# A decoder layer on one core: the cyclic plan of side work gives way to a list schedule of all jobs, and the expert weights get a ring of eight buffers

## What was changed

A table of durations for every kind of job and a table of what each job needs replace the cyclic plan. When the kernel is built, a list scheduler places all jobs of all four batches, the scan steps among them and the DMA issues of SyncE too, on one time line: each engine takes the ready job that is due first; on VectorE side work goes ahead of the loop as long as a budget of 1.25 us per step lasts. Jobs of VectorE that are listed as sharing the port, and all jobs of GpSimd, are not placed at the same time. The result is again a fixed order per engine, now with no phase that belongs to one batch. The PSUM banks of the side work are given out by the same scheduler, and the two products that fold weights (`weff`, `wout`) become jobs.

The ring of expert weights grows from four buffers to eight. Its memory is also that of the scan's tiles (`b_all`, `scan_in`, `state`, `dt_ring`, `u2` and others are views of it). Six experts are loaded after the last gating multiply of batch 3 and two more after the last shared weights, both ahead of the second part; from then on a load runs four experts ahead. The ring of rows stays at four, the ring of results grows from two to four.

```diff
--- before
+++ after
-AHEAD_ACT, AHEAD_POOL = 1, 2
-FOLD_AT = (-1, 16)
...
-ROOM = {"pe": 2.6, "act": 2.6, "dve": 1.3, "pool": 1.5}
-LAG = {"dve": {"dve": 0.5, "act": 1, "pool": 1, "pe": 1}, "act": {"dve": 1, "act": 0, "pool": 1, "pe": 1},
...
-def _plan():
-
-    load = {}
...
-def side_work(engine, phase, step):
-
-    return [(task, phase + off, i) for s, off, task, i in PLAN[engine]
-            if s == step and 0 <= phase + off < B]
...
+COST = {
+    "pe": {"in_proj": 1.9, "x_proj": 3.6, "dt_proj": 0.95, "b_bcast": 0.45, "ln0_T": 0.7, "c_proj": 6.0, "c_T": 0.6,
...
+    "sp": {"ctx": 0.5, "tile": 0.5, "shared": 0.5, "down": 0.5, "store": 0.5, "batch": 0.5, "blank": 1.0, "early": 3.0,
+           "early_rest": 1.0},
+}
+ENGINE = {task: engine for engine in COST for task in COST[engine]}
+
+LANDS = {"ctx": 5.0, "tile": 2.8, "shared": 4.5, "down": 4.5, "store": 3.0, "batch": 5.5, "blank": 28.0, "scatter": 3.0,
+         "early": 0.0, "early_rest": 0.0}
+HANDOFF, OWN = 0.2, 0.06
+
+SHARES_PORT = ("conv", "u_gate", "split", "e_round", "dt", "dtu", "c_norm", "rope_add", "g_mul", "route", "slots")
+LOADED, WEIGHED = 7.0, 12.0
+
+LOOP = ("c_bcast", "state_sum", "decay", "scan", "times_c", "scan_in")
+SIDE_PER_STEP, SIDE_MOST = 1.25, 2.5
...
+def needs(task, b, i):
+
+    c = i // NS if task in LOOP else i
+    k, m = b * STEPS + i, b * CH + i
+    return {
+        "in_proj": [("ctx", b, 0)],
...
+        "ffn_gate_lo": [("ln2_T_copy", b, TT - 1), ("shared", b, i), ("pv", min(b + 1, B - 1), TT - 1), ("ffn_down", b - 1, TT - 1)] + ([("ffn_up", b, i - 1)] if i else []), "ffn_gate": [("ffn_gate_lo", b, i)],
...
+        "decay": [of_step("scan", k - N_DA), ("dt", b, c)],
+        "scan": [("decay", b, i), ("scan_in", b, i), of_step("times_c", k - N_H)],
+        "times_c": [("scan", b, i), ("c_bcast", b, i), of_step("state_sum", k - N_HC)],
...
+        "early": [("y_gate", B - 1, CH - 1)], "early_rest": [("early", B - 1, 0), ("down", B - 1, 1)],
...
+FRONT = ("in_proj", "u_copy", "conv_first", "conv", "conv_tanh", "u_gate", "x_proj", "x_copy", "split", "dt_proj", "dt_exp",
+         "e_round", "e_rest", "ln", "log1p", "dt", "dtu", "b_bcast", "b_copy", "weff", "weff_copy", "wout", "wout_copy", "lat_sum")
+GATED = ("g_tanh", "g_mul", "g_T", "y_skip", "y_copy", "y_gate", "y_add")
+MOE = ("ln2_stats", "ln2_aggr", "ln2_rstd", "ln2_norm", "ln2_T", "ln2_T_copy", "logits", "logits_tanh", "route", "earlier",
+       "slots", "scatter", "shared", "down", "store")
+
+
+def due(job):
+
+    task, b, i = job
+    if task in FRONT or task == "ctx":
+        return b - 0.6
+    if task in GATED:
+        return b + (i + 1) / CH
+    if task in MOE:
+        return b + 1.3
+    if task.startswith("ffn"):
+        return b + 1.7
+    return b - 0.2
...
+def schedule():
...
+    def admit(j):
+        start = 0.0
+        for w in after[j]:
+            if w[0] == j[0]:
+                start = max(start, issued[w])
+            else:
+                start = max(start, ends[w] + (OWN if ENGINE[w[0]] == ENGINE[j[0]] else HANDOFF))
+        if j[0] in ("weff", "lat_sum"):
+            start = max(start, WEIGHED)
+        if j == ("ctx", 0, 0):
+            start = LOADED - COST["sp"]["ctx"] - LANDS["ctx"]
+        can[j] = start
+        pending[ENGINE[j[0]]].append(j)
...
+    side = SIDE_MOST
+    while any(pending.values()):
+        best = None
+        for engine, waiting in pending.items():
+            if not waiting:
+                continue
+            starts = []
+            for j in waiting:
+                start = max(can[j], free[engine])
+                if j[0] in READER:
+                    start = max(start, min(bank_free.values()))
+                if j[0] in SHARES_PORT:
+                    start = max(start, port["pool"])
+                if engine == "pool":
+                    start = max(start, port["dve"])
+                starts.append((start, j))
+            first = min(s for s, _ in starts)
+            if first == float("inf"):
+                continue
+            now = [(s, j) for s, j in starts if s <= first + 0.05]
+            loop = [x for x in now if x[1][0] in LOOP]
+            others = [x for x in now if x[1][0] not in LOOP]
+            if engine == "dve" and loop and others and side <= 0:
+                others = []
+            if engine == "dve" and others:
+                loop = []
+            if loop:
+                others = []
+            start, j = max(loop or others, key=lambda x: (-due(x[1]), tall[x[1]], x[1]))
+            if best is None or start < best[0]:
+                best = (start, engine, j)
+        assert best, "no bank comes free"
+        start, engine, j = best
+        pending[engine].remove(j)
+        order[engine].append(j)
+        ended = start + cost(j)
+        free[engine] = ended
+        issued[j] = ended
+        if engine == "pool":
+            port["pool"] = ended
+        if j[0] in SHARES_PORT:
+            port["dve"] = ended
+        ends[j] = ended + LANDS.get(j[0], 0.0)
+        if engine == "dve":
+            if j[0] == "scan":
+                side = min(side + SIDE_PER_STEP, SIDE_MOST)
+            elif j[0] != "times_c":
+                side -= cost(j)
+        if j[0] in READER:
+            bank = min((g for g in GENERAL if bank_free[g] <= start), key=lambda g: bank_free[g])
+            bank_of[j], bank_before[j] = bank, bank_user.get(bank)
+            bank_user[bank], bank_free[bank] = j, float("inf")
...
+ORDER, BANK, BEFORE, ENDS = schedule()
...
+        ex_w = stack.enter_context(nc.sbuf_tensor("ex_w", [P, N_W, WCOLS], F32))
+        ex_flat = ex_w[:, :, :].rearrange("p j w -> p (j w)")
+
+        def load_expert(sp, e, j):
+            sp.dma_start(ex_w[:, j, :], expert_w[bass.ts(e, P), :]).then_inc(w_in[j], 16)
...
+            b_all = scan_sb(NS, T)
+            scan_in = scan_sb(N_DBU, T)
+            state = scan_sb(N_H, T)
+            state_c = scan_sb(N_HC, T)
+            dt_ring = scan_sb(N_DT, T)
+            dtu = scan_sb(CH, T)
+            u2 = scan_sb(2, CH, T)
...
+                def early(b, i):
+
+                    sp.wait_ge(*done("y_gate", B - 1, CH - 1))
+                    for e in range(N_EARLY):
+                        load_expert(sp, e, e)
...
+                def early_rest(b, i):
+                    for e in range(N_EARLY, N_W):
+                        load_expert(sp, e, e)
...
+                for task, b, i in ORDER["sp"]:
+                    tasks[task](b, i)
...
-                    for step in range(STEPS):
-                        if (phase, step) == FOLD_AT:
-                            fold()
-                        k = phase * STEPS + step
-                        if 0 <= phase < B:
-                            dve.wait_ge(S["decay"], k + 1)
-                            dve.wait_ge(S["scan_in"], k + 1)
-                            if k >= N_H:
-                                dve.wait_ge(S["times_c"], k - N_H + 1)
-                            V.tensor_tensor_scan(state[:, k % N_H, :], decay_ps[k % N_DA][:, :], scan_in[:, k % N_DBU, :],
-                                                 0.0, ALU.mult, ALU.add).then_inc(S["scan"], 1)
-                        for task, b, i in side_work("dve", phase, step):
-                            tasks[task](b, i)
-                        if 0 <= k - 1 < NK:
-                            times_c(k - 1)
-                        for task, b, i in side_work("dve", phase, step + 0.5):
-                            tasks[task](b, i)
+                for task, b, i in ORDER["dve"]:
+                    tasks[task](b, i)
 
...
-N_W, N_X = 4, 2
+N_W, N_R, N_X, N_O = 8, 4, 2, 4
+N_EARLY, AHEAD_W = 6, 4
...
-            if again:
-
-                sp.wait_ge(down, e - N_W + 1)
-                sp.wait_ge(ids, e - N_W + 1)
-            sp.dma_start(rows[:, j, :], rows_dram[bass.ts(e, CAP), :]).then_inc(r_in[j], 16)
-            sp.dma_start(wts[:, j, :], expert_w[bass.ts(e, P), :]).then_inc(w_in[j], 16)
-
-        all_experts(sp, load)
+            if again or j >= N_R:
+
+                sp.wait_ge(down, e - N_R + 1)
+                sp.wait_ge(ids, e - N_R + 1)
+            sp.dma_start(rows[:, j % N_R, :], rows_dram[bass.ts(e, CAP), :]).then_inc(r_in[j % N_R], 16)
+            if (again or j >= N_W - AHEAD_W) and left >= AHEAD_W:
+                load_expert(sp, e + AHEAD_W, (j + AHEAD_W) % N_W)
+
+        for e in range(E):
+            load(e, e % N_W, e >= N_W, E - 1 - e)
...
-                copy_out(e - 1, (j - 1) % N_X, again or j >= 1 + N_X)
+                copy_out(e - 1, (j - 1) % N_O, again or j >= 1 + N_O)
...
-                dve.wait_ge(added, 16 * (e - N_X + 1))
-            V.tensor_copy(ob[:, i, :], down_ps[i][:, :]).then_inc(down_copy, 1)
+                dve.wait_ge(added, 16 * (e - N_O + 1))
+            V.tensor_copy(ob[:, i, :], down_ps[i % N_X][:, :]).then_inc(down_copy, 1)
```

(152 more changed lines are left out.)

367 lines of the change are left out of this document (196 added, 171 removed).

## What the kernel has to compute

```python
x = x + attn(layernorm(x))                  # latent 64 wide, causal softmax, rotary q and k
x = x + xattn(ctx_1024, layernorm(x))       # state space scan, gated by z = layernorm(x)
x = x + ffn(layernorm(x))                   # 32 routed experts and one shared one

# xattn, for each token, 512 channels, 16 states
state = state * exp(dt * A) + (dt * u) * b  # an independent recurrence of each channel and state
y = sum_over_states(state * c) + D * u
y = y * silu(z)

# ffn: top 4 of 32 experts, from 2 of 4 groups; 128 slots per expert; shared: 512 -> 512 -> 512
h  = silu(rows @ w1[e]) * (rows @ w3[e])
out = sum over the 4 chosen of weight * (h @ w2[e])  +  silu(x @ gate) * (x @ up) @ down
```

## Baseline

| | |
|---|---|
| time, median of 3 runs (lowest to highest) | 1255.49 us (1253.51 to 1258.34) |
| the profiled execution: time, span | 1257.63 us, 1255.7 us |
| granted TensorE clock, mean over the span | 0.776 |
| busy: TensorE, VectorE, ScalarE, GpSimd | 75%, 66%, 35%, 45% |
| first scan step starts, last scan step starts | 98.6 us, 914.3 us |
| first load of expert weights issued | 992.8 us |
| moved by DMA in all | 109.83 MB |

### Its profile

The page is one execution under the profiler, slowest core; times in us unless marked ns, Lnnn a source line. Parts: engine busy times, 40 slices in busy tenths (PEclk is TensorE's granted clock), DMA queues, the critical chain, the costliest instruction groups (busy, mean ns, idle before and its releaser), DMA issues. The chain is left out here.

```text
span 1255.7 us, 11854 instructions
## 1 busy us (share of the span) xinstructions
PE 940.4 (75%) x3258; PEld 505.4 (40%) x3258; DVE 828.5 (66%) x1481; ACT 439.6 (35%) x757; POOL 564.6 (45%) x514
## 2 busy tenths in 40 slices
PE   3378667677787796769689777879669698888883
PEld 1144334434353453435345444534453244333431
DVE  4428888877999987789898778799835132222221
ACT  3435346444544434445453444323320021111110
POOL 0433457654454786444478744448802211111112
PEclk8657665766787886588898658889559798888897
DMA  3450001000020220002011200011101598888883
GB/s 114 144 208 1 17 1 44 24 0 1 0 68 17 77 96 30 1 1 68 17 51 37 80 1 1 18 34 46 45 1 56 197 325 288 267 268 269 270 273 44
DMA packets 35706, 109.83 MB, mean 87 GB/s; under 512 B 7200, under 2 KB 7904, under 8 KB 31552
## 3 DMA queue, kind: packets, MB, share of 16 engines
q1 hardware_dynamic: 25920, 97.79, 21.2%
q0 software_dynamic: 9728, 11.37, 5.2%
HBM read 84.67 MB, written 38.80 MB: 98 GB/s over the span
## 5 line engine op out<-in xcount | busy, mean ns | idle before, releaser
L598 POOL TENSOR_TENSOR scan_in<-dtu,b_all 128x512 f32<-128x512 f32 x256 | 340.6, 1331 | 336.6 <-DVE state L1130 333.2
L1130 DVE TENSOR_TENSOR_SCAN state<-bank,scan_in 128x512 f32<-128x512 f32 x256 | 311.8, 1218 | 23.1 <-ACT bank L803 6.5
L1320 PE MATMUL bank<-bc_parts,cb 96*128 96x512 bf16 x256 | 125.8, 492 | 183.3 <-DVE state_c L1118 182.5
L803 ACT ACTIVATE bank<-dt_ring,a_neg 128x512 f32<-128x512 f32 x256 | 175.1, 689 | 160.1 <-DVE state L1130 159.9
L1328 PE MATMUL bank<-cf,state_c 128*128 128x128 f32 x1024 | 209.0, 342 | 0.5 <-DVE state_c L1118 0.5
L1328 PEld LDWEIGHTS bank<-cf,state_c 128*128 128x128 f32 x1024 | 170.9, 180 | 47.6 <-issue 36.2
L1118 DVE TENSOR_TENSOR state_c<-state,bank 128x512 f32<-128x512 f32 x256 | 171.4, 670 | 0.1
L1320 PEld LDWEIGHTS bank<-bc_parts,cb 96*128 96x128 bf16 x256 | 26.5, 104 | 304.3 <-DVE state_c L1118 286.2
L1546 POOL DMA_INDIRECT out<-ex_out,ex_token x32 | 49.5, 1545 | 215.7 <-DVE ex_out L1533 171.1
L1443 PE MATMUL ex_bank<-ex_w,ex_rowsT 128*128 128x512 f32 x256 | 132.6, 645 | 3.7 <-DMA ex_w<-expert_w 2.9
L1290 PE MATMUL bank<-xT,shw 128*128 128x512 f32 x256 | 131.4, 648 | 1.5 <-DMA shw<-shared_w 1.5
(11 more groups left out here) (173 smaller groups left out, 1225.3 us busy)
## 6 DMA issues: line engine op xcount, KB each, us to landing
ex_w<-expert_w SPq DMA_DIRECT2D x32, 1536.0 KB, 8.7
shw<-shared_w SPq DMA_DIRECT2D x24, 512.0 KB, 4.0
rows_dram<-rowx SPq DMA_DIRECT2D x1, 8448.0 KB, 28.5
ex_rows<-rows_dram SPq DMA_DIRECT2D x32, 264.0 KB, 4.8
xr<-x_in SPq DMA_DIRECT2D x16, 256.0 KB, 2.7
base<-x_in SPq DMA_DIRECT2D x4, 1024.0 KB, 5.5
out<-base SPq DMA_DIRECT2D x16, 256.0 KB
xr<-ctx_t SPq DMA_DIRECT2D x4, 512.0 KB, 5.5
```

The costliest lines, as they stand in the source:

```text
L598: nc.gpsimd.tensor_tensor(scan_in[:, k % N_DBU, :], dtu[:, c, :], b_all[:, n, :], ALU.mult).then_inc(S["scan_in"], 1)
L803: nc.scalar.activation(decay_ps[k % N_DA][:, :], dt_of(b, c), ACT.Exp, scale=a_neg[:, c, n:n + 1]).then_inc(S["decay"], 1)
L1130: V.tensor_tensor_scan(state[:, k % N_H, :], decay_ps[k % N_DA][:, :], scan_in[:, k % N_DBU, :], 0.0, ALU.mult, ALU.add).then_inc(S["scan" ...
L1320: MM(cb_ps[k % N_CB][:, :], pick[:, NS + n:NS + n + 1].to_broadcast([96, P]), bc_parts[:, b % 2, :], start=True, stop=True).then_inc(S["c_ ...
```

## Expected

Three successive stretches were taken to set the time: scans bound by VectorE, the tail's router and scatter chain, and experts bound by TensorE and serial adds. 1255 - 57 - 6 - 45 = 1147 us, range 1105 to 1190.

## Timing with the edit

The edit saved 7.1% of the run time.

The kernel after takes 1164.52 us (median of 4 runs, 1164.07 to 1171.95) against 1255.82 us before; the ratio is 0.9287, 95% interval 0.9245 to 0.9328. The forecast was 1147 us with a range of 1105 to 1190 us.

A forecast was written before the change was run, and what follows sets the result against it.

The forecast's parts named there:

- the scans start 36 us earlier: Start of the scans: first scan at about 62 us instead of 98.56, scans ending at 858 instead of 915.5, gain 57 us.
- among the scans 80 us of idle time stay: VectorE among the scans: 80 us idle instead of 113.6, beside about 716 us of work.
- the tail gives 6 us: Tail of 90 us with router and scatter: the chain stays, only the wait for the first weights goes, about 6 us.
- the experts give 45 us: Experts, 250.2 us: early weight loads and four result buffers leave TensorE and serial adds bounding near 205 us, gain 45 us.
- The sum: Whole kernel: gains of 57, 6 and 45 us taken from 1255 us give 1147 us.
- The way to slower: Fixed order by wrong durations: each of 256 steps loses 0.5 us, 128 us more, ending at 1275 us; slower had chance 0.04.

## Looking back

### Why the prediction held in sum, and which terms were mis-sized

**The outcome.** The kernel became 91 us faster. With only the expert part put back to its four weight buffers and two result buffers it took 1185.9 us against 1254.4 us before. So the list schedule gives 68.5 us, and the eight weight buffers, the early loads and the four result buffers give the other 21.4 us. The main cause is that VectorE, the busiest engine up to the last scan, waits less there: it is idle for 116.0 us instead of 173.9 us, and its busy time is 727.8 us instead of 741.6 us, since instructions that follow without a gap overlap a little.

**What makes the schedule work.** The order depends on the scheduler knowing roughly how long the jobs are. With each engine's mean duration for all its jobs, the scan steps too, the kernel took 1356.3 us, 8% more than before the change: an engine takes its instructions in a fixed order, and VectorE stood in front of jobs whose input wasn't there (up to 12.1 us in one wait), once for 114 us without a scan while the next scan's inputs were written. The precision for the side work matters little: with the coarse numbers of the old plan for it, 1.7 us for a projection of 7.1 us among them, and the measured ones for the scan loop, the kernel took 1171.0 us, 6.5 us more, which is hardly beyond the spread of the runs. Whether it is the flat durations of the loop's own steps or those of the long side jobs that cost the 192 us wasn't tried apart. How the rest of the 68.5 us divides between one line for all batches, the longest-chain rule and the budget for side work wasn't tried apart.

**Step: the scans start 36 us earlier, and that is worth its length less the work moved in.** The start came as said, 35.1 us earlier (98.6 to 63.5 us), the idle time among the scans as well (82.7 us; 80 had been forecast). VectorE's work among them was mis-sized: it was to rise to 716 us and was 697.6 us, although 8.1 us did move in (VectorE's work ahead of the first scan fell from 38.3 to 30.2 us), since the loop's instructions now overlap by 12.8 us in all. So the scans ended at 843.8 us where 858 had been forecast. And the reason that I gave for the gain was wrong. With the first scan held back to 88.7 us and nothing else changed in the scheduler's rules, the kernel took 1163.0 us, not more. The scans of batch 0 can't get more than two channel groups ahead of batch 0's attention, since the sum of the third group needs a PSUM bank that is emptied only after the first group's gating; in the kernel after they stand still from 153 to 197 us for that, and with the late start from 166 to 186.5 us. An early start only makes that stop longer. The stop is read from the trace and the semaphores; a kernel without that need wasn't tried. The step that failed is to take the first scan's time as the start of the bound stretch: what counted was all idle time of VectorE, up to the last scan.

**Step: among the scans 80 us of idle time stay, since the port, the waits and the clock stay.** This was right in size, 82.7 us, and the port is no part of the gain. Without the port model, the scheduler's rule that keeps the listed jobs of VectorE and those of GpSimd apart, the kernel took 1166.6 us, 1164.5 us with it. The model does something, though: without it the mean convolution step took 1178 ns instead of 984 ns and VectorE was busy 21 us longer, but idle 32 us less. The Trainium skill, SBUF — State Buffer, "Who interferes with whom", states that a VectorE instruction with two inputs in SBUF contends with a GpSimd instruction that reads SBUF; the convolution step has two such inputs, and the trace agrees: one alone took 740 ns, one that began while such an instruction of GpSimd ran took 1200 ns, and the mean rose to 1178 ns where GpSimd's work was placed with no regard to it. The kernel before, with no port model and idle 174 us, had 852 ns.

**Step: the tail gives 6 us, the wait for the first weights.** Up to the end of the first expert's eight matmuls, where the forecast cut it, the tail fell from 90.0 to 84.6 us, so 5.4 us, but by luck. From the load of the first rows to the first of these matmuls passed 4.7 us instead of 6.8 us: the weights were there, but the rows still had to be loaded and turned, so that this wait gave 2.1 us. The other 3.3 us came from elsewhere, 2.4 us ahead of that load and 0.9 us in the matmuls themselves.

**Step: the experts give 45 us.** They gave 17.1 us (250.2 to 233.1 us) with the cut of the forecast, 19.7 us (263.4 to 243.7 us) from the first load of rows on, and this is the term that was mis-sized. I held the stretch to be near TensorE's bound, about 205 us, once a quarter of the weights had moved ahead and the copy had left the chain. But each add to the output waits for the one before, and the period of the adds fell only from 7.63 us (27 intervals, 205.9 us, in the chain before) to 6.98 us (27 intervals, 188.4 us). The step that failed is the reading of the chain. The copy of 0.70 us that the profile shows between two adds was no link of it: from the landing of one add to the start of the next passed 0.86 us with a copy between them, at the last add, where no copy is left, and in the kernel after. The copy ran beside GpSimd's own issue, which waits for the same landing, so taking it out could give nothing. What is left in the period is the transfer of an add, 4.4 us at the end, where no weights are loading, and still up to 11.4 us while they were. The gain came from there: 6.1 us a transfer on average instead of 6.8 us. That repeats: the two kernels with the four weight buffers have periods of 7.63 and 7.53 us, the five serial ones with eight 6.97 to 7.10 us. That the reason is fewer loads beside the adds (226 GB/s instead of 256) fits, but the early loads and the two rings weren't tried apart. With the adds split into two chains of the same bytes, the odd experts' results left out of the output, the stretch from the load of rows took 203.7 us instead of 243.7 us and the kernel 1124.9 us: the serial adds alone cost 39.6 us, and behind them lies TensorE with 5.81 us per expert, the bound that I had forecast (193.2 us by the forecast's cut, for which I had said about 205). I had named the adds as a bound beside TensorE and did not multiply their period by the count: 32 times the 7.63 us of the trace before is 244 us, and even 32 times 6.98 is 223 us.

**The sum.** 57, 6 and 45 us were forecast, 71.7, 5.4 and 17.1 us came, each with the cuts of the forecast. The two large errors had opposite signs, so that 108 us against 94.2 us looks better than its terms; that the sum held is in part luck.

**The way to slower.** The rival that I named, a fixed order by wrong durations that ends near 1275 us, was a real one, but by another path: with flat durations the kernel went to 1356 us, and the loss lay in long stops of the scans, one of them of 114 us, and not in a little at each of the 256 steps. The durations that the change brings keep it away, and so did durations of the side work that are three times off for some jobs.

### What to carry to other kernels

A static order for in-order engines needs rough durations, here good ones for the loop and side jobs right to within a factor of three or so; one mean for all was not enough. Check it by the waits of the bounding engine, since one job placed too early holds up ready work behind it. Sum that engine's idle time over the whole stretch rather than from its first useful instruction: an earlier start is lost again if some later need ties it to another chain. An instruction that a chain of waits shows between two transfers need not be a link: see what the next transfer waits for in the code, and compare the gap with one where the instruction is missing. And where each step waits for the last one's transfer, multiply the period of that chain by its count, at the latency under load, before counting on another engine's bound.

### What the runs showed of the hardware

An indirect add of 128 rows of 2 KB landed 4.4 us after its issue where nothing else was moving and up to 11.4 us beside loads of 1.5 MB; two such adds under way at once took 8.7 us each (median), and the 32 of them still fitted into a stretch 40 us shorter than one after the other. From the landing of one add to the start of the next passed 0.86 us, with a copy of 0.70 us of VectorE beside GpSimd's issue or without one. The same VectorE instruction with two inputs in SBUF took 740 ns alone, 1200 ns in one place beside an instruction of GpSimd, and 852, 984 or 1178 ns on average in three orders of the same work.
